# A perceiver block with a mixture of experts: the first overflow block is always processed, its preparation among the last experts' steps

## Chip, cores and metric

One Trainium2 chip, one core. The metric is the device time of one execution in microseconds (us), lower is better.

## The reference, cut to what matters

```
x = x + cross_attention(layernorm(x), ctx, mask)          # x: 16 x 64 x 512
x = x + self_attention(layernorm(x), w_q, w_k, w_v, w_o)  # 16 heads of 32
x = x + ffn(layernorm(x), ...)                            # 1024 tokens x 512

def ffn(x):                       # T = 1024 tokens, 32 experts, top 4
    w, sel = routing(x, gate_w)   # softmax weights of the 4 best experts, made to sum to 1
    cw_large[t, sel] += w         # T x 32
    cw_small[t, sel // 2] += w    # T x 16: two experts share one small expert
    large = sum_e (silu(x Wg[e])  * (x Wu[e])  * cw_large[:, e]) Wd[e]    # inner size 192
    small = sum_c (silu(x cWg[c]) * (x cWu[c]) * cw_small[:, c]) cWd[c]   # inner size 128
    return large + 0.05 * small
```

## The kernel before

The first half runs over 8 tiles of 128 tokens: cross attention, self attention, third layer norm, gate, and the choice of experts. The normed rows go to a scratch in DRAM (`xn_dram`), the sum so far goes to the output, and GpSimd scatters each token and its weight to the lists of its four experts (`list_dram`, a region of `REGION` entries for each expert).

The second half has one step for each of the E = 32 experts (0 to 31, written `experts(engine, step)` on every engine). An expert's step takes the first CAP = 208 tokens of its list. SyncE loads the list twice (`load_idx` for the gather, `load_back` for weights and the add) and the expert's weights (`load_gu`, `load_d`, and for each second expert `load_c`, `load_cd`). GpSimd gathers the tokens' rows from DRAM into `xg` (`gather_rows`) and at the end adds the expert's scaled rows to the output in DRAM (`add_rows`, two indirect transfers an expert; each add waits until the one before has landed, semaphore `added`). TensorE turns the rows (`turn_rows`), does the gate and up matmuls (`gate_up`, `pair_gate_up`) and the down matmuls (`down`). ScalarE and VectorE split rows and weights into a high and a low part (three float32r matmuls stand for one of float32), do silu and the product, and scale the result by the token's weight (`y_out`: block 0 of 128 tokens on ScalarE, the rest on VectorE). The engines run one to three steps apart: gather of expert e+3 beside the add of e-1, turning of e+1 ahead of gate and up of e, down of e-1 behind it.

Tokens of an expert beyond the 208th are overflow, in blocks of 128. VectorE works out, ahead of the first step, how many there are and for each block the expert, the pair and the list row (`meta_f`, `meta_i`, up to KMAX = 28 entries; `meta_ready` says they are there). After the last expert, each engine reads the count into a register and loops over the blocks (`overflow`, `block_c(k)`). A block is computed in plain float32, with the weights as they come from DRAM, in the buffers of even experts. Its steps are: list (`idx_c`) and weights on SyncE; gather on GpSimd; four transposes, gate and up (40 instructions), down (6) on TensorE; silu on ScalarE; copy of the turned rows (`xn1T`), products and scaling on VectorE; one add on GpSimd. GpSimd has the first block's gather already in step 30, ahead of `add_rows` of expert 29 (`first_of_c`), but SyncE loads that block's list only in `block_c`, after the last expert.

The order of work on each engine is that of the program; nothing plans it at run time.

Of the kernel before, what the change touches and what calls it, by code (L numbers as in the profile page):

```python
# [24 lines left out]
CREDIT = 2  # L25
# [23 lines left out]
def perceiver_moe(nc, x, ctx_in, mask, w_q, w_k, w_v, w_o, gate_w, Wg, Wu, Wd, cWg, cWu, cWd, out):  # L49
# [32 lines left out]
    with ExitStack() as stack:  # L82
# [255 lines left out]
        def experts(eng, step):  # L338

            step(Expert(0, 0))  # L340
            with eng.Fori(0, E // 4 - 1) as i:
                for m in range(1, 5):
                    step(Expert(i, m))
            for m in range(1, 4):
                step(Expert(E // 4 - 1, m))

        def overflow(eng, step):

            eng.wait_ge(meta_ready, 1)
            count = eng.value_load(meta_i[0:1, 0, 0:1], min_val=0, max_val=KMAX)  # L350
            with eng.If(count > 0):
                with eng.Fori(0, count) as k:
                    step(k)

        def settle(eng):

            eng.sem_inc(settled, 1)
# [11 lines left out]
        def chunks(ap, n):  # L369
            return ap.rearrange("p (c n) -> p c n", n=n)  # L370

        @block.sync
        def _(sp):
# [79 lines left out]
            def load_cd(x, q):  # L453
                sp.dma_start(raw_cd, cWd[bass.ds(x, 1)].rearrange("o i d -> (o i) d")).then_inc(q, DMA)
# [20 lines left out]

            def step(x):
                nxt, nxt2, nxt3, last = x.ahead(1), x.ahead(2), x.ahead(3), x.ahead(-1)
                if nxt3 is not None:
                    sp.wait_ge(sg["xT_full"], x.e + CREDIT)
                    load_idx(nxt3)  # L480
                if nxt2 is not None:
                    sp.wait_ge(sg["wlo_done"], x.e + 1 + CREDIT)
                    load_gu(nxt2.e, raw_gu[x.par], gu_loaded[x.par])
                    if x.first_of_pair:

                        load_c(nxt2.half, c_loaded)
                if nxt is not None:
                    if last is not None:
                        sp.wait_ge(sg["dlo_done"], x.e + CREDIT)
                    load_d(nxt.e, raw_d[nxt.par], d_loaded[nxt.par])  # L490
                    if nxt.first_of_pair:
                        load_cd(nxt.half, cd_loaded)
                load_back(x)

            experts(sp, step)

            def block_c(k):
                sp.wait_ge(sv["c_added"], k + 1)
                settle(sp)
                ek = sp.value_load(meta_i[0:1, 1, bass.ds(k, 1)], min_val=0, max_val=E - 1)  # L500
                ck = sp.value_load(meta_i[0:1, 2, bass.ds(k, 1)], min_val=0, max_val=E // 2 - 1)
                rk = sp.value_load(meta_i[0:1, 3, bass.ds(k, 1)], min_val=0, max_val=E * REGION - P)
                sp.dma_start(idx_c[:, :], list_dram[bass.ds(rk, P), :]).then_inc(sv["c_idx_loaded"], DMA)

                sp.wait_ge(sg["wlo_done"], E - 1 + CREDIT)
                load_gu(ek, raw_gu[0], sv["c_w_loaded"])
                load_c(ck, sv["c_w_loaded"])
                sp.wait_ge(sg["dlo_done"], E - 1 + CREDIT)
                load_d(ek, raw_d[0], sv["c_w_loaded"])
                load_cd(ck, sv["c_w_loaded"])  # L510

            overflow(sp, block_c)

# [3 lines left out]
        def _(pool):  # L517
# [108 lines left out]
            def step(x):  # L626
                if x.ahead(3) is not None:
                    gather_rows(x.ahead(3))
                else:
                    first_of_c(x)  # L630
                if x.ahead(-1) is not None:
                    add_rows(x.ahead(-1))

# [2 lines left out]
            def gather_c(k):  # L636
                pool.wait_ge(sv["c_idx_loaded"], (k + 1) * DMA)
                settle(pool)
                gather(xg[0][:, 0, :], idx_c[:, 0:1]).then_inc(sv["c_gathered"], DMA)
# [6 lines left out]
                pool.wait_ge(added, k * DMA + ADDED + (E * 2 + 1) * DMA)  # L646
                pool.sem_inc(sv["c_added"], 1)

            def first_of_c(x):

                if x.par == 1:
                    return
                pool.wait_ge(sg["xT_full"], x.e + 1 + CREDIT)
                with pool.If(count > 0):
                    gather_c(0)

            pool.wait_ge(meta_ready, 1)
            count = pool.value_load(meta_i[0:1, 0, 0:1], min_val=0, max_val=KMAX)
            pool.sem_inc(sv["c_added"], 1)
            experts(pool, step)  # L660
            add_rows(Expert(E // 4 - 1, 3))
            with pool.If(count > 0):
                add_c(0)
            with pool.If(count > 1):
                with pool.Fori(1, count) as k:
                    gather_c(k)
# [5 lines left out]
        def _(pe):  # L672
# [287 lines left out]
                if x.first_of_pair:  # L960
                    pair_gate_up(x)

            experts(pe, step)
            down(Expert(E // 4 - 1, 3))


            def block_c(k):
                pe.wait_ge(sv["c_gathered"], (k + 1) * DMA)
                for c in range(NC):
                    last = nc.tensor.transpose(tp[0][:, c * P:(c + 1) * P], xg[0][:, 0, c * P:(c + 1) * P], ident[:, :])  # L970
                last.then_inc(sv["c_xT_full"], 1)
                pe.wait_ge(sv["c_xT_done"], k + 1)
                pe.wait_ge(sv["c_w_loaded"], (k + 1) * (8 * DMA))
                for j in range(3):
                    for s in range(1 if j == 1 else 2):
                        for c in range(NC):
                            o = 2 * P if j else s * P
                            lhsT = raw_gu[0][:, c, o:o + P] if j < 2 else raw_c[:, s, c, :]
                            last = nc.tensor.matmul(g_bank[j][:, s * P:(s + 1) * P], lhsT, xn1T[:, c, :],
                                                    start=(c == 0), stop=(c == NC - 1))  # L980
                last.then_inc(sv["c_gu_done"], 1)
                pe.wait_ge(sv["c_mul_done"], k + 1)
# [3 lines left out]
                last.then_inc(sv["c_y_full"], 1)  # L986

            overflow(pe, block_c)

        @block.scalar  # L990
        def _(act):
# [160 lines left out]
                    pair_a_hi(x)  # L1152

            act.wait_ge(pads_zero, 1)
            experts(act, step)
            y_out(Expert(E // 4 - 1, 3))


            def block_c(k):
                act.wait_ge(sv["c_gu_done"], k + 1)  # L1160
                silu_large(P)
                nc.scalar.activation(act_g[:, 2, 0:P], g_bank[2][:, 0:P], ACT.Silu).then_inc(sv["c_silu_done"], 1)

            overflow(act, block_c)

        @block.vector
        def _(dve):
# [239 lines left out]

            meta_sc, meta_sc2 = sc[0:1, 0:KMAX, :], sc2[0:1, 0:KMAX, :]
            link(v.tensor_tensor(meta_sc, spread(cum[0:1, :], 1, KMAX), spread(ordi[:, :], 2, E), ALU.is_le))
            link(v.tensor_reduce(meta_f[:, 1, :], meta_sc, AX.X, ALU.add))  # L1410
            link(v.tensor_tensor(meta_sc2, meta_sc, spread(nblk[0:1, :], 1, KMAX), ALU.mult))
            link(v.tensor_reduce(meta_f[:, 2, :], meta_sc2, AX.X, ALU.add))

# [79 lines left out]
                    pair_multiply(x)  # L1493
                    pair_a_lo(x)

            experts(dve, step)
            y_out(Expert(E // 4 - 1, 3))

            def block_c(k):
                dve.wait_ge(sv["c_xT_full"], k + 1)
                v.tensor_copy(xn1T[:, :, :], chunks(tp[0], P)).then_inc(sv["c_xT_done"], 1)
                dve.wait_ge(sv["c_silu_done"], k + 1)
                v.tensor_tensor(act_a[:, 0, 0:P], act_g[:, 0, 0:P], g_bank[1][:, 0:P], ALU.mult)
                v.tensor_tensor(act_a[F2:P, 1, 0:P], act_g[F2:P, 1, 0:P], g_bank[0][F2:P, P:2 * P], ALU.mult)
                v.scalar_tensor_tensor(out=act_a[:, 2, 0:P], in0=act_g[:, 2, 0:P], scalar=SMALL_SCALE,
                                       in1=g_bank[2][:, P:2 * P], op0=ALU.mult, op1=ALU.mult).then_inc(
                                           sv["c_mul_done"], 1)
                dve.wait_ge(sv["c_y_full"], k + 1)  # L1510
                dve.wait_ge(sv["c_idx_loaded"], (k + 1) * DMA)
                dve.wait_ge(added, k * DMA + ADDED + E * 2 * DMA)
                v.tensor_scalar(y_sb[0][:, 0, :], y_bank[0][:, :], idx_c[:, 1:2].bitcast(F32), None,
                                ALU.mult).then_inc(sv["c_y_done"], 1)

            overflow(dve, block_c)

# [24 lines left out]
```

## Time and profile before

| | us |
|---|---|
| median of 3 runs | 629.35 (628.06 to 631.97) |
| the profiled execution | 628.32 |
| its span, first to last instruction | 626.3 |
| TensorE busy | 557.9 |
| VectorE busy | 409.5 |
| ScalarE busy | 293.2 |
| GpSimd busy | 253.1 |
| mean granted TensorE clock | 0.962 |

The span is what the trace sees; the 2.0 us between it and the time of that execution lie outside of the first and the last instruction. Busy times overlap, so they do not add up to the span.

### The profile page before, as it was taken

To read this page: it belongs to the slowest core of one execution; us is meant where nothing else is said; L and a number is where in the kernel's file an instruction comes from. 1 tells how busy PE (TensorE), PEld (TensorE's weight loads), DVE (VectorE), ACT (ScalarE), POOL (GpSimd) and SP (SyncE) were. 2 spreads that over 40 slices of the span, in tenths; PEclk is the share of its full clock that TensorE was granted. 3 is DMA by queue.
4 is the path that set the end of the run, shared out by engine and by line. 5 is a ranking of instruction groups with operands and counts; after the bars stand their busy time and mean duration, and the time that the engine had idled before them with its cause. 6 is when DMAs were issued, how large, how long until landed. Compare 5 with 4: busy or idle time off the path is not lost.

```text
span 626.3 us, 13892 instructions
## 1 busy us (share of the span) xinstructions
PE 557.9 (89%) x4734; PEld 480.2 (77%) x4735; DVE 409.5 (65%) x817; ACT 293.2 (47%) x487; POOL 253.1 (40%) x211
## 2 busy tenths in 40 slices
PE   3799999999999995139999999999999999999972
PEld 3485877868687673139999999999899899998961
DVE  2436566767676666756788658757887678875631
ACT  1333333323242321126768555747677676774510
POOL 5000012122121222451476566565765656656342
PEclk9899999999999999559999999999999999999987
DMA  9810321303111000655988998889888899778452
GB/s 247 228 59 19 104 82 41 120 2 119 53 66 52 2 35 35 185 147 148 237 213 229 203 260 218 211 176 266 221 206 218 196 258 250 203 214 195 104 123 27
DMA packets 94960, 93.54 MB, mean 149 GB/s; under 512 B 30589, under 2 KB 64381, under 8 KB 94928
## 3 DMA queue, kind: packets, MB, share of 16 engines
q1 hardware_dynamic: 81232, 76.26, 42.6%
q0 software_dynamic: 13696, 16.85, 14.0%
q8 instruction: 20, 0.33, 0.2%
q14 instruction: 12, 0.10, 0.1%
HBM read 85.66 MB, written 18.40 MB: 166 GB/s over the span
## 4 chain that ended last, share of the span: by engine, by line
PE 77%; DVE 5%; DMA 5%; issue 4%; ACT 4%; POOL 2%; SPq 1%; ACTq 0%; DVEq 0%; POOLq 0%
PE bank L948 12%; PE bank L910 11%; PE bank L743 9%; PE tpair L685 6%; PE bank L712 6%; PE bank L922 5%; PE pair L922 5%; PE pair L910 5%; PE bank L773 4%; PE bank L735 2%; DMA xn<-in_L_attn_w_k_dram 2%; PE pair L762 2%; PE bank L726 2%; PE tpair L884 2%; PE bank L792 1%
## 5 line engine op out<-in xcount | busy, mean ns | idle before, releaser
L610 POOL DMA_INDIRECT out_dram<-ctx_sb,back x64 | 124.7, 1949 | 111.3 <-DMA out_dram<-ctx_sb,back 56.5
L597 POOL DMA_INDIRECT ctx_sb<-xn_scratch,idx x64 | 72.3, 1130 | 34.2 <-issue 25.1
L520 POOL TENSOR_TENSOR rstd<-vare,neghalf 128x1 f32<-128x1 f32 x24 | 13.4, 560 | 161.3 <-DVE vare L1187 161.1
L910 PE MATMUL bank<-xT_hi,gu_hi 128*128 128x208 f32 x256 | 73.2, 286 | 4.4 <-DVE probs_buf L1443 4.4
L910 PE MATMUL bank<-xT_hi,gu_lo 128*128 128x208 f32 x256 | 70.8, 277 | 0.0
L910 PE MATMUL bank<-xT_lo,gu_hi 128*128 128x208 f32 x256 | 70.8, 276 | 0.0
L910 PEld LDWEIGHTS bank<-xT_hi,gu_hi 128*128 128x128 f32 x256 | 49.8, 194 | 5.4 <-DVE probs_buf L1443 4.3
L571 POOL DMA_INDIRECT list_scratch<-entry,slot x32 | 31.9, 998 | 48.5 <-issue 22.7
L910 PEld LDWEIGHTS bank<-xT_hi,gu_lo 128*128 128x128 f32 x256 | 49.8, 195 | 0.0
L910 PEld LDWEIGHTS bank<-xT_lo,gu_hi 128*128 128x128 f32 x256 | 49.8, 195 | 0.0
L884 PE MATMUL tpair<-ident,ctx_sb 128*128 128x128 f32 x128 | 27.7, 283 | 19.8 <-DMA ctx_sb<-xn_scratch,idx 19.8
L1427 DVE TENSOR_TENSOR gu_lo<-wqT,gu_hi 128x1536 fp32r<-128x1536 f32 x16 | 28.1, 1759 | 19.6 <-ACT cgu_hi L1093 19.4
L1427 DVE TENSOR_TENSOR dn_lo<-wvT,dn_hi 128x1024 fp32r<-128x1024 f32 x32 | 39.1, 1222 | 1.3 <-ACT cdn_hi L1120 0.7
L948 PE MATMUL bank<-dn_hi,aT_hi 128*128 128x512 f32 x98 | 39.0, 398 | 1.1 <-DVE aT_lo L1427 1.1
L1110 ACT ACTIVATE probs_buf<-pair 128x416 f32<-128x416 f32 x16 | 8.3, 517 | 66.6 <-PE bank L922 66.6
L1427 DVE TENSOR_TENSOR xT_lo<-tpair,xT_hi 128x832 fp32r<-128x832 f32 x32 | 32.6, 1019 | 8.9 <-ACT xT_hi L1086 8.9
L948 PE MATMUL bank<-dn_lo,aT_hi 128*128 128x512 f32 x98 | 38.4, 392 | 0.0
L1452 DVE SCALAR_TENSOR_TENSOR probs_buf<-probs_buf,bank 128x416 f32<-128x416 f32 x16 | 9.4, 588 | 43.4 <-ACT probs_buf L1110 43.4
L1086 ACT CAST xT_hi<-tpair 128x832 fp32r<-128x832 f32 x32 | 27.1, 848 | 19.3 <-PE tpair L885 19.1
L910 PE MATMUL pair<-xT_hi,gu_hi 128*128 128x208 f32 x128 | 35.1, 274 | 0.0
L910 PE MATMUL pair<-xT_lo,gu_hi 128*128 128x208 f32 x128 | 35.1, 274 | 0.0
L910 PE MATMUL pair<-xT_hi,gu_lo 128*128 128x208 f32 x128 | 35.1, 274 | 0.0
(226 smaller groups left out, 1542.9 us busy)
## 6 DMA issues: line engine op xcount, KB each, us to landing
wvT<-in_L_ffn_Wd_dram SPq DMA_DIRECT2D x33, 256.0 KB
wvT<-in_L_ffn_Wd_dram SPq DMA_DIRECT2D x66, 128.0 KB
ctx_sb<-in_ctx_dram SPq DMA_DIRECT2D x8, 1024.0 KB, 5.2
wqT<-in_L_ffn_Wg_dram SPq DMA_DIRECT2D x17, 384.0 KB
wqT<-in_L_ffn_Wu_dram SPq DMA_DIRECT2D x17, 384.0 KB
wkT<-in_L_ffn_Wg_dram SPq DMA_DIRECT2D x16, 384.0 KB
wkT<-in_L_ffn_Wu_dram SPq DMA_DIRECT2D x16, 384.0 KB
woT<-in_L_ffn_cWg_dram SPq DMA_DIRECT2D x17, 256.0 KB, 4.9
```

Of the source, the lines that this page charges most:

```text
L571: nc.gpsimd.indirect_dma_start(list_dram, bass.IndirectOffsetOnAxis(ap=slot[:, x.par, k:k + 1], axis=0), entry[:, x.par, k, :], None).then ...
L597: return nc.gpsimd.indirect_dma_start(dst, None, xn_dram, bass.IndirectOffsetOnAxis(ap=at, axis=0), bounds_check=B * S - 1, oob_is_err=False)
L610: return nc.gpsimd.indirect_dma_start(of, bass.IndirectOffsetOnAxis(ap=at, axis=0), src, None, bounds_check=B * S - 1, oob_is_err=False, c ...
L685: last = nc.tensor.transpose(dst, src, ident[0:size, 0:size])
L712: last = nc.tensor.matmul(dst, lhsT[:, c, :], rhs[:, c, :], start=(c == 0), stop=(c == NC - 1))
L743: last = nc.tensor.matmul(dst[:, ec * P:(ec + 1) * P], wT[w][:, dc, ec * P:(ec + 1) * P], xn2T[:, dc, :], start=(dc == 0), stop=(dc == NC ...
L884: nc.tensor.transpose(rows_ps[:, c, 0:P], xg[x.par][:, 0, c * P:(c + 1) * P], ident[:, :])
L910: last = nc.tensor.matmul(dst, lhsT(pw, c), xT[px][:, c, x.par, :], start=(c == 0 and n == 0), stop=(c == NC - 1 and n == 2))
L922: last = nc.tensor.matmul(pair_bank[s], cw[pw][:, s, c, :], xT[px][:, c, :, :].rearrange("p a n -> p (a n)"), start=(c == 0 and n == 0), s ...
L948: last = nc.tensor.matmul(y_bank[blk][:, :], lhsT, rhs, start=(n == 0), stop=(n == len(terms) - 1))
L1086: copy(xT[0][:, :, x.par, :], rows_ps[:, :, 0:CAP]).then_inc(sg["xhi_done"], 1)
L1427: return v.tensor_tensor(dst_of(parts[1]), src, plain(dst_of(parts[0])), ALU.subtract)
```

## The change

With the change every engine processes overflow block 0 without looking at the count, and the loop runs from block 1 only. Block 0's parts have places of their own:

- SyncE: its list load in step 30, ahead of that step's other loads; its weights in step 31, ahead of the last `load_back`.
- GpSimd: its gather in step 30 without a branch; its add after the last expert's add, without a branch.
- TensorE: its transposes after step 31 and ahead of the last expert's `down`; its gate and up behind that; then a wait for the last expert's first scaling, then its down.
- ScalarE: its silu after the last expert's scaling.
- VectorE: the copy of its rows ahead of the last expert's scaling; products behind it; its own scaling waits for the adds up to expert 30 (before: up to expert 31).
- VectorE, ahead of the experts: one more operation on the table of blocks, a minimum with E - 1, so that the expert's number is valid where there is no overflow.

```
-            with eng.If(count > 0):
-                with eng.Fori(0, count) as k:
+            with eng.If(count > 1):
+                with eng.Fori(1, count) as k:
                     step(k)
...
             def step(x):
                 nxt, nxt2, nxt3, last = x.ahead(1), x.ahead(2), x.ahead(3), x.ahead(-1)
+                if nxt2 is None and nxt is not None:
+                    sp.wait_ge(meta_ready, 1)
+                    load_idx_c(0)
                 if nxt3 is not None:
...
+                else:
+                    load_weights_c(0)
                 load_back(x)
...
                 if x.ahead(3) is not None:
                     gather_rows(x.ahead(3))
-                else:
-                    first_of_c(x)
+                elif x.par == 0:
+                    pool.wait_ge(sg["xT_full"], x.e + 1 + CREDIT)
+                    gather_c(0)
...
             add_rows(Expert(E // 4 - 1, 3))
-            with pool.If(count > 0):
-                add_c(0)
+            add_c(0)
...
+            experts(pe, step)
+            turn_c(0)
+            down(Expert(E // 4 - 1, 3))
+            gate_up_c(0)
+            pe.wait_ge(sg["y0_done"], E + CREDIT)
+            down_c(0)
+
+            def block_c(k):
+                turn_c(k)
+                gate_up_c(k)
+                down_c(k)
...
+            experts(act, step)
+            y_out(Expert(E // 4 - 1, 3))
+            block_c(0)
             overflow(act, block_c)
...
-            link(v.tensor_reduce(meta_f[:, 1, :], meta_sc, AX.X, ALU.add))
+            link(v.tensor_reduce(meta_f[:, 3, :], meta_sc, AX.X, ALU.add))
+            link(v.tensor_scalar(meta_f[:, 1, :], meta_f[:, 3, :], float(E - 1), None, ALU.min))
...
+            experts(dve, step)
+            rows_c(0)
+            y_out(Expert(E // 4 - 1, 3))
+            multiply_c(0)
+            dve.wait_ge(added, ADDED + (E - 1) * 2 * DMA)
+            y_out_c(0)
```

`load_idx_c`, `load_weights_c`, `turn_c`, `gate_up_c`, `down_c`, `rows_c`, `multiply_c` and `y_out_c` are the parts of the old `block_c` of their engines, cut apart and otherwise unchanged, but for VectorE's wait named above.

## Rows read from the trace of the kernel before

**Rows 1.** The page's first line: the span.
```profile
span 626.3 us, 13892 instructions
```

**Rows 2.** The list of transfers: target<-source, queue, count, size, median us to landing.
```profile
wvT<-in_L_ffn_Wd_dram SPq DMA_DIRECT2D x33, 256.0 KB
...
ctx_sb<-xn_scratch,idx_c POOLq DMA_INDIRECT x1, 7.5
```

**Rows 3.** The chain of waits from 560 us: start us, us, what.
```profile
590.08 2.06 DMA idx_c<-list_scratch
...
597.99 3.94 PE bank L948 x16
601.93 1.81 issue
603.74 0.59 DVE ctx_sb L1477
...
604.97 0.70 DVE xn1T L1503
...
605.79 3.27 PE bank L979 x16
609.06 3.10 PE pair L979 x24
612.18 0.05 ACT probs_buf L1097
...
619.01 1.55 POOL out_dram L610
```

**Rows 4.** GpSimd in order of time, 585 to 612 us: start, us, instruction, [idle before].
```profile
585.85 1.55 POOL L610 DMA_INDIRECT out_dram<-ctx_sb,back  x1 [0.30 <-issue]
593.08 1.41 POOL L597 DMA_INDIRECT ctx_sb<-xn_scratch,idx_c  x1 [5.67 <-DMA idx_c<-list_scratch]
594.80 1.58 POOL L610 DMA_INDIRECT out_dram<-ctx_sb,back  x1 [0.31 <-issue]
596.68 1.76 POOL L610 DMA_INDIRECT out_dram<-ctx_sb,back  x1 [0.30 <-issue]
604.63 1.55 POOL L610 DMA_INDIRECT out_dram<-ctx_sb,back  x1 [6.19 <-DVE ctx_sb L1477]
606.49 1.42 POOL L610 DMA_INDIRECT out_dram<-ctx_sb,back  x1 [0.30 <-issue]
610.43 1.55 POOL L610 DMA_INDIRECT out_dram<-ctx_sb,back  x1 [2.52 <-DMA out_dram<-ctx_sb,back]
```

**Rows 5.** SyncE's queue: a wait from 560 us on, then issues in order of time.
```profile
SPq L445 <- DVE dn_lo L1427: 11.9, 1, 11.9
...
581.60 4.87 SPq L463 DMA_DIRECT2D back<-list_scratch  x2
...
590.63 0.82 SPq L441 DMA_DIRECT2D wqT<-in_L_ffn_Wg_dram  x1
...
595.10 0.55 SPq L454 DMA_DIRECT2D woT<-in_L_ffn_cWd_dram  x1
```

**Rows 6.** TensorE in order of time, 597 to 612 us.
```profile
597.99 0.50 PE L948 MATMUL bank<-dn_hi,aT_hi 128*128 128x512 f32 x1 [1.07 <-DVE aT_lo L1427]
...
601.75 0.60 PE L970 MATMUL tpair<-ident,ctx_sb 128*128 128x128 f32 x4
...
610.20 1.95 PE L979 MATMUL pair<-xn1T,woT 128*128 128x128 f32 x16
```

**Rows 7.** Windows: stretch, length, busy time of each engine, granted clock, DMA share, GB/s.
```profile
606.80:607.80 1.00, 1.00 (x7) 1.00 (x7) 0.00 (x0) 0.00 (x0) 1.00 (x1) 0.50 1.03 121
...
609.80:610.80 1.00, 1.00 (x11) 1.00 (x11) 0.00 (x0) 0.00 (x0) 0.37 (x1) 1.00 0.00 0
...
612.20:617.20 5.00, 2.84 (x6) 1.06 (x6) 0.87 (x3) 1.07 (x4) 1.42 (x1) 1.00 0.46 62
```

**Rows 8.** VectorE at the first expert, in order of time.
```profile
274.43 1.02 DVE L1427 TENSOR_TENSOR xT_lo<-tpair,xT_hi 128x832 fp32r<-128x832 f32 x1 [0.81 <-ACT xT_hi L1086]
```

More of the change, by code:

```diff
@@ L492, in step, with load_idx_c, load_weights_c @@
                         load_cd(nxt.half, cd_loaded)
+                else:
+                    load_weights_c(0)
                 load_back(x)
[L495 to L499, printed above, removed]
+            def load_idx_c(k):
+                rk = sp.value_load(meta_i[0:1, 3, bass.ds(k, 1)], min_val=0, max_val=E * REGION - P)
+                sp.dma_start(idx_c[:, :], list_dram[bass.ds(rk, P), :]).then_inc(sv["c_idx_loaded"], DMA)
+            def load_weights_c(k):
                 ek = sp.value_load(meta_i[0:1, 1, bass.ds(k, 1)], min_val=0, max_val=E - 1)
                 ck = sp.value_load(meta_i[0:1, 2, bass.ds(k, 1)], min_val=0, max_val=E // 2 - 1)
-                rk = sp.value_load(meta_i[0:1, 3, bass.ds(k, 1)], min_val=0, max_val=E * REGION - P)
-                sp.dma_start(idx_c[:, :], list_dram[bass.ds(rk, P), :]).then_inc(sv["c_idx_loaded"], DMA)
                 sp.wait_ge(sg["wlo_done"], E - 1 + CREDIT)
@@ L510, in block_c @@
                 load_cd(ck, sv["c_w_loaded"])
+            experts(sp, step)
+            def block_c(k):
+                sp.wait_ge(sv["c_added"], k)
+                settle(sp)
+                load_idx_c(k)
+                load_weights_c(k)
             overflow(sp, block_c)
@@ L647, in add_c @@
                 pool.sem_inc(sv["c_added"], 1)
[L649 to L653, printed above, removed]
-                with pool.If(count > 0):
-                    gather_c(0)
             pool.wait_ge(meta_ready, 1)
             count = pool.value_load(meta_i[0:1, 0, 0:1], min_val=0, max_val=KMAX)
-            pool.sem_inc(sv["c_added"], 1)
             experts(pool, step)
             add_rows(Expert(E // 4 - 1, 3))
-            with pool.If(count > 0):
-                add_c(0)
+            add_c(0)
             with pool.If(count > 1):
@@ L961, in step, with turn_c @@
                     pair_gate_up(x)
-            experts(pe, step)
-            down(Expert(E // 4 - 1, 3))
-            def block_c(k):
+            def turn_c(k):
                 pe.wait_ge(sv["c_gathered"], (k + 1) * DMA)
@@ L971, in block_c, with gate_up_c @@
                 last.then_inc(sv["c_xT_full"], 1)
+            def gate_up_c(k):
                 pe.wait_ge(sv["c_xT_done"], k + 1)
@@ L981, in block_c, with down_c @@
                 last.then_inc(sv["c_gu_done"], 1)
+            def down_c(k):
                 pe.wait_ge(sv["c_mul_done"], k + 1)
@@ L986, in block_c @@
                 last.then_inc(sv["c_y_full"], 1)
+            experts(pe, step)
[4 more added lines that the diff above has]
+            down_c(0)
+            def block_c(k):
+                turn_c(k)
+                gate_up_c(k)
+                down_c(k)
             overflow(pe, block_c)
@@ L1154, in _ @@
             act.wait_ge(pads_zero, 1)
-            experts(act, step)
-            y_out(Expert(E // 4 - 1, 3))
             def block_c(k):
@@ L1494, in step, with rows_c, multiply_c @@
                     pair_a_lo(x)
-            experts(dve, step)
-            y_out(Expert(E // 4 - 1, 3))
-            def block_c(k):
+            def rows_c(k):
                 dve.wait_ge(sv["c_xT_full"], k + 1)
                 v.tensor_copy(xn1T[:, :, :], chunks(tp[0], P)).then_inc(sv["c_xT_done"], 1)
+            def multiply_c(k):
                 dve.wait_ge(sv["c_silu_done"], k + 1)
@@ L1509, in block_c, with y_out_c @@
                                            sv["c_mul_done"], 1)
+            def y_out_c(k):
                 dve.wait_ge(sv["c_y_full"], k + 1)
                 dve.wait_ge(sv["c_idx_loaded"], (k + 1) * DMA)
-                dve.wait_ge(added, k * DMA + ADDED + E * 2 * DMA)
                 v.tensor_scalar(y_sb[0][:, 0, :], y_bank[0][:, :], idx_c[:, 1:2].bitcast(F32), None,
                                 ALU.mult).then_inc(sv["c_y_done"], 1)
+            experts(dve, step)
[4 more added lines that the diff above has]
+            y_out_c(0)
+            def block_c(k):
+                rows_c(k)
+                multiply_c(k)
+                y_out_c(k)
             overflow(dve, block_c)
```

## Prediction

> **What bounds the kernel now.** I read the page first, then the list of transfers, and then only the end of the kernel, since the diff touches nothing before the expert steps but one small VectorE instruction. The page gives the span [rows 1]. The list of transfers shows 33 loads of Wd's large part for 32 experts [rows 2]: on this data there is exactly one overflow block, so the loop over blocks runs once before the change, and after it the loop body never runs. The work is the same in both kernels; only its place differs.
>
> The chain of waits of the last 30 us [rows 3] shows the reader where one block costs time. TensorE does the last expert's output from 597.99 to 601.93 [rows 3]. It then stands still until 605.79, because the block's transposed rows must be copied by VectorE, and VectorE is stuck in the last expert's own output scaling: that waits for expert 29's add to land, runs at 603.74, and only then do VectorE's loop entry and its copy at 604.97 follow. After that comes a chain in which nothing overlaps: 40 matmul instructions (605.79 to 612.18), silu, products, down matmuls, scaling, and the add issued at 619.01. From there to the end of the span are 7.3 us.
>
> The GpSimd rows [rows 4] show why expert 29's add is late. GpSimd's order is add 28, block gather, add 29, add 30. The gather is issued at 593.08, after a wait for its list, and add 29 stands behind it at 594.80. The rows of SyncE's queue [rows 5] show the source: the list's load goes out at 590.08 [rows 3], after the loop entry and three register reads that start only when the last expert's list load is out (581.60 plus 4.87 = 586.47). So 3.6 us of SyncE work are on the path to the gather, and the weights follow behind.
>
> **The change, part by part.**
>
> *List load, moved.* It goes ahead of the Wd load of step 30. SyncE waited 11.9 us there for VectorE's release [rows 5], so one register read and one issue (all three reads, the loop entry and the branch together took 3.6 us) hide in it. If that cover were gone, they would delay a Wd load that ScalarE needs much later. Cost nothing. The list took 2.06 us to land before [rows 3], so it is there before GpSimd needs it.
>
> *Weights, moved.* SyncE reaches them right after the list load that was issued at 581.60. With two register reads, bounded above by the 3.6 us, the first weight load goes out by 585.8; the last was issued 4.5 us after the first before (590.63, 595.10), so by 590.3, and adding the 0.55 us of that issue by 590.9. Before, they had certainly landed by 605.79, 10.1 us after their last issue, when the matmuls used them without waiting. The same bound gives 601.0 now, still ahead of 601.93. Queued behind them on SyncE is the last expert's list load: before at 586, now near 590 to 591; the output scaling that wants it comes after 600. Cost nothing, with some 3 us of cover even if it lands as slowly as the gather (7.5 us [rows 2]).
>
> *Gather, moved.* GpSimd's branch is gone, the list is there, so the gather starts when add 28's issue ends: 585.85 + 1.55 = 587.40, plus the 0.3 us seen between issues (594.80 + 1.58 to 596.68): 587.7 instead of 593.08. With 7.5 us to land, which was seen beside the weight burst [rows 2], it lands at 595.2.
>
> *Row turning, moved ahead of the last expert's down matmuls.* This adds a wait on TensorE with the whole end of the kernel behind it. TensorE is idle for 1.07 us before 597.99, waiting for VectorE's last difference [rows 6], that is from 596.92. The four transposes (0.60 us at 601.75 before [rows 6]) fit in that pause if the rows have landed by about 597.4. By 595.2 they have, with 2.2 us to spare. Cost nothing. VectorE then copies the block's rows (0.70 us) after expert 30's scaling, before 600, while TensorE is in the down matmuls.
>
> *The wait of 3.86 us, removed.* Gate and up of the block now start when the down matmuls end: 601.93 instead of 605.79. Gain 3.86 us.
>
> *The clock.* The windows [rows 7] show a granted clock of 0.50 (1.2 GHz) from 606.80 on and of 1.00 (2.4 GHz) again by 609.80, all of it soon after the 3.86 us pause. After the 2.1 us pause for silu and products it stayed at 1.00 (row 612.20 to 617.20). Without the long pause there is no reason for the drop; the idle time left before is 1.07 us, partly filled by transposes. The 16 instructions at full clock took 1.95 us [rows 6]; with 0.275 us of pipeline in the last one that is 0.112 us each, so 40 take 39 x 0.112 + 0.275 = 4.64 us instead of 6.39. Gain 1.75 us; bounds 0 (it drops anyway) and 1.75. I take 1.75.
>
> *The rest of the chain* from the last of these matmuls to the add's issue (612.18 to 619.01, 6.83 us) is the same instructions in the same order. Silu and products cannot be reached by the other waits: the last expert's scalings are done by then.
>
> *The added minimum* on VectorE is one operation on 28 numbers, about 0.2 us, ahead of the first expert. VectorE stood idle for 0.81 us soon behind it [rows 8], waiting for ScalarE. Cost nothing, at most 0.2 us.
>
> *Sum.* The add goes out at 601.93 + 4.64 + 6.83 = 613.40 instead of 619.01: 5.6 us less. The profiled execution took 628.32 us, so it would take 622.7. That execution is 1.0 us below the median of the runs shown, 629.35; by the same difference the median becomes 623.7.
>
> *The second chain that could become the bound* is GpSimd's: add 29, 30, 31, each waiting for the one before to land, then the block's add. Add 29 starts when add 28 has landed. In quiet, an issue end to the next dependent issue is 2.5 us (606.49 + 1.42 = 607.91 to 610.43); beside the weight burst it was 6.2 us (596.68 + 1.76 = 598.44 to 604.63) [rows 4]. From 587.40 that is 589.9 to 593.6. Its issue takes 3.6 us, then 2.5 to 6.2 more: add 30 at 599.5 (its data are ready near 598.6, plus 0.9 us of GpSimd's reaction) to 603.4. Then 5.8 us a round (604.63 to 610.43): add 31 at 605.3 to 609.2, the block's add from 611.1 to 615.0. The weights now move before 596, so I take the earlier half: not the bound.
>
> **The rivals.**
>
> *A. The adds' chain binds* (chance 0.15). At its late end the block's add goes out at 615.0 instead of 613.4: 4.0 us less than before, 625.3. For it: the weight burst now lies beside adds 28 and 29. Against it: 1.7 us or more of slack from the middle on.
>
> *B. The clock drops anyway* (0.12). Then 3.9 us are gained, 625.5. For it: the drop came with a delay, inside the busy stretch. Against it: no pause over 1.1 us precedes.
>
> *C. The gather lands late, and the new wait holds the last expert back; slower than before* (0.05, with its mild form of 1 to 3 us lost another 0.08, at 625 to 626.5). Mechanism: the gather shares the DMA engines with 2 MB of weights. If it lands at G after 597.4, the down matmuls move to G + 0.6; once TensorE's pause from 596.9 is like the 3.86 us one, the slow clock comes back too and the 1.75 us are gone. Gain and loss balance at G + 0.6 - 597.99 = 3.86, G about 601.2; at 604 the time would be near 632. It takes a landing of 13.5 us or more after 587.7; the one seen took 7.5. The Trainium skill, page "DMA: Bandwidth & Descriptors", section "SWDGE vs HWDGE vs iDMA", says that each DMA engine serves the transfers from GpSimd and those from SyncE in turn; by that rule the burst slows the gather but cannot shut it out, which is what the 7.5 us row shows as well. The page "TensorE: Matmul & The Clock Gate", section "HAM oscillation", has a long wait for a transfer pay the slow clock anew each time; the drop after 605.8 agrees.
>
> *D. The block does not come off the path* (0.03): some resource I do not see holds gate and up back, as if weights landed after 604; 1 us gained or less, 628.5.
>
> **How the numbers follow.** The forecast case holds 0.57: 623.7, from 622.5 to 624.8 with the scatter of the runs and the quarter microseconds in starts and ends. Range: it must take in A, B and mild C, and reaches down for an ending a microsecond or so better than the sum: 621.5 to 627.0. About 1% (6.3 us) is what a measurement tells from no change here; the forecast is 0.9%, just inside, so of its own 0.57 some 0.27 fall below 623.06; A, B, mild C and D are within 1%; C proper is slower by over 1% in about half its cases. Faster 0.28, same 0.69, slower 0.03.
>
> **What would show it.** In the changed kernel: the gather issued near 588 and add 29 near 591 to 594; four transposes ahead of the last down matmuls, which still start near 598; the 40 matmul instructions following them with no gap, in about 4.6 us, at a granted clock of 1.00; the block's add near 613.4, released by VectorE's scaling and not by a landing add. The prediction is wrong if the down matmuls start later, if the last scalings wait for add 29 beyond 602, or if the end of the add chain names a transfer as releaser.

## Result and profile after

| | before | after |
|---|---|---|
| median | 629.26 (20 runs) | 626.28 (20 runs) |
| ratio | | 0.9951, 95% interval 0.9931 to 0.9972 |
| profiled execution | 628.32 | 624.80 |
| its span | 626.3 | 622.7 |
| mean granted TensorE clock | 0.962 | 0.964 |

The change is worth 0.5%, 3.1 us (1.8 to 4.3), where 5.6 were forecast. The sign and the range held, and the size was a little over half of the forecast. The ratios here and below leave out the executions that took over 1.5% longer than the fastest of their kernel.

GpSimd after the change, in order of time, against [rows 4]:

```profile
583.33 3.10 POOL L622 DMA_INDIRECT out_dram<-ctx_sb,back  x1 [6.45 <-DVE ctx_sb L1495]
586.74 1.54 POOL L622 DMA_INDIRECT out_dram<-ctx_sb,back  x1 [0.31 <-issue]
588.58 1.10 POOL L609 DMA_INDIRECT ctx_sb<-xn_scratch,idx_c  x1 [0.30 <-issue]
595.59 1.57 POOL L622 DMA_INDIRECT out_dram<-ctx_sb,back  x1 [5.91 <-DMA out_dram<-ctx_sb,back]
597.47 1.87 POOL L622 DMA_INDIRECT out_dram<-ctx_sb,back  x1 [0.30 <-issue]
602.63 1.55 POOL L622 DMA_INDIRECT out_dram<-ctx_sb,back  x1 [3.30 <-ACT ctx_sb L1153]
604.49 1.42 POOL L622 DMA_INDIRECT out_dram<-ctx_sb,back  x1 [0.30 <-issue]
608.40 1.55 POOL L622 DMA_INDIRECT out_dram<-ctx_sb,back  x1 [2.49 <-DMA out_dram<-ctx_sb,back]
610.33 1.42 POOL L622 DMA_INDIRECT out_dram<-ctx_sb,back  x1 [0.37 <-issue]
615.39 1.55 POOL L622 DMA_INDIRECT out_dram<-ctx_sb,idx_c  x1 [3.65 <-DMA out_dram<-ctx_sb,back]
```

The gather stands where it was forecast (588.58, with a start that is 0.9 us later, see below), but the reader should look at the last row: the block's add was released by a landing add, not by VectorE. The chain of waits after the change says the same, and gives the length of each landing. Against [rows 3], which ran through TensorE, this one runs through nothing but adds from 583 us to the end:

```profile
586.74 7.86 DMA out_dram<-ctx_sb,back
...
597.47 4.20 DMA out_dram<-ctx_sb,back
...
604.49 2.94 DMA out_dram<-ctx_sb,back
...
610.33 4.22 DMA out_dram<-ctx_sb,back
```

TensorE after the change (against [rows 6]) did all that was forecast of it: the four transposes fit into the pause, the last down matmuls follow VectorE's last difference as before, and gate and up follow them without a gap, 40 instructions in 4.63 us (602.66 to 605.34 + 1.95):

```profile
597.66 0.60 PE L970 MATMUL tpair<-ident,ctx_sb 128*128 128x128 f32 x4
598.89 0.50 PE L951 MATMUL bank<-dn_hi,aT_hi 128*128 128x512 f32 x1 [0.62 <-DVE aT_lo L1445]
...
602.66 1.95 PE L982 MATMUL bank<-xn1T,wqT 128*128 128x128 f32 x16
604.45 1.06 PE L982 MATMUL pair<-xn1T,wqT 128*128 128x128 f32 x8
605.34 1.95 PE L982 MATMUL pair<-xn1T,woT 128*128 128x128 f32 x16
```

SyncE's queue after the change (against [rows 5]): the block's list goes out in SyncE's idle time, the Wd load behind it is not late (0.9 us later than before, as the whole end is), and the eight weight loads lie beside adds 28.

```profile
569.94 0.35 SPq L503 DMA_DIRECT2D idx_c<-list_scratch  x1
580.96 0.33 SPq L445 DMA_DIRECT2D wvT<-in_L_ffn_Wd_dram  x1
...
584.41 0.63 SPq L441 DMA_DIRECT2D wqT<-in_L_ffn_Wg_dram  x1
...
589.82 0.70 SPq L454 DMA_DIRECT2D woT<-in_L_ffn_cWd_dram  x1
```

**A common landmark.** The changed kernel's experts run 0.7 to 0.9 us later in its profiled execution, which is put down to GpSimd's scatters and not to the change (see the end of this text). To compare ends, I count from ScalarE's last cast of turned rows, which neither kernel's block touches; the first row is of before, the second of after:

```profile
579.97 0.85 ACT L1086 CAST xT_hi<-tpair 128x832 fp32r<-128x832 f32 x1
```
```profile
580.86 0.84 ACT L1104 CAST xT_hi<-tpair 128x832 fp32r<-128x832 f32 x1
```

From there to the block's add it is 39.04 us before and 34.53 after, and 7.3 us from that add's issue to the span's end in both. So the end of the kernel became 4.5 us shorter in these two executions, 1.1 less than the sum said. TensorE's side, which is its matmuls with the silu, products and scaling that hang on them, kept to the sum: VectorE's last scaling starts at 612.43 and takes 0.75 us, and with the 0.9 us from a scaling's end to the issue (618.13 to 619.01 before) the add could have gone out at 614.1, 33.2 us behind the landmark. The adds' chain let it go 1.3 us later.

### The profile page after: what moved, and what is told of

The parts are those of the page before. It is cut to its first block, busy times and chain, and to the rows that moved or that the text cites. A ratio compares the mean times of both kernels' runs of the same rounds, so it can differ in the third digit from the quotient of the medians.

```text
span 622.7 us, 13871 instructions
## 1 busy us (share of the span) xinstructions
PE 557.6 (90%) x4734; PEld 479.6 (77%) x4735; DVE 409.6 (66%) x818; ACT 293.1 (47%) x487; POOL 250.6 (40%) x211
## 4 chain that ended last, share of the span: by engine, by line
PE 75%; DMA 8%; DVE 5%; issue 4%; ACT 4%; POOL 2%; SPq 1%; ACTq 0%; POOLq 0%; DVEq 0%
PE bank L951 12%; PE bank L913 11%; PE bank L746 9%; PE tpair L688 6%; PE bank L715 6%; PE bank L925 5%; PE pair L925 5%; PE pair L913 5%; PE bank L776 4%; DMA out_dram<-ctx_sb,back 3%; DMA xn<-in_L_attn_w_k_dram 2%; PE bank L738 2%; PE pair L765 2%; PE bank L729 2%; PE tpair L887 2%
## 5 line engine op out<-in xcount | busy, mean ns | idle before, releaser
L609 POOL DMA_INDIRECT ctx_sb<-xn_scratch,idx x64 | 70.3, 1099 | 35.2 <-issue 25.7
```

The costliest lines, as they stand in the source:

```text
L609: return nc.gpsimd.indirect_dma_start(dst, None, xn_dram, bass.IndirectOffsetOnAxis(ap=at, axis=0), bounds_check=B * S - 1, oob_is_err=False)
```

## Experiments

All were timed in five rounds beside the kernel before. "To the add" is the time from the landmark to the block's add in the one profiled execution of each; the ratio is taken as above. Each kernel has one profile, so a single number of the last column carries what one execution differs from the next: e1 has the changed kernel's end, instruction for instruction, and its 35.51 us are 1.0 more.

| | ratio to before | interval | to the add, us |
|---|---|---|---|
| before | 1 | | 39.04 |
| after | 0.9951 | 0.9931 to 0.9972 | 34.53 |
| e1_no_min | 0.9962 | 0.9930 to 0.9993 | 35.51 |
| e2_no_last_add | 1.0019 | 0.9991 to 1.0048 | 34.71 |
| e3_weights_after_add28 | 0.9961 | 0.9930 to 0.9992 | 34.82 |
| e4_weights_split | 0.9927 | 0.9897 to 0.9957 | 34.68 |
| f1_before_filled | 0.9996 | 0.9967 to 1.0025 | 38.97 |
| f2_after_filled | 0.9911 | 0.9873 to 0.9949 | 34.52 |
| f3_before_list_early | 0.9953 | 0.9930 to 0.9977 | 35.64 |
| f4_turn_copy_behind | 0.9940 | 0.9913 to 0.9966 | 37.98 |
| g1_add28_first_filled | 0.9921 | 0.9881 to 0.9961 | 34.04 |
| g2_no_weight_loads | 0.9922 | 0.9888 to 0.9957 | 34.49 |
| g3_split_filled | 0.9899 | 0.9862 to 0.9935 | 33.16 |
| g4_longer_turn | 0.9941 | 0.9908 to 0.9973 | 35.87 |

**e1_no_min: is it the added operation?**

```
-            link(v.tensor_reduce(meta_f[:, 3, :], meta_sc, AX.X, ALU.add))
-            link(v.tensor_scalar(meta_f[:, 1, :], meta_f[:, 3, :], float(E - 1), None, ALU.min))
+            link(v.tensor_reduce(meta_f[:, 1, :], meta_sc, AX.X, ALU.add))
```

> The changed kernel without the added minimum with E - 1 on VectorE. Theory 1 (the missing 2.5 us went to the chain of adds at the end, and to GpSimd's scatters, which took 0.8 us longer in the profiled run): the same time as the changed kernel within 0.3 us, some 626 us, and VectorE's first weight difference 0.2 us earlier, with the first expert's rows still coming from the gather. Theory 2 (the added operation delays the first expert's weights and so all 32 experts): 0.8 us less than the changed kernel.

0.9962: no gain over the changed kernel's 0.9951, though the runs alone leave room for the 0.8 us of theory 2 (the difference of the two ratios is 0.7 us more, give or take 2.4). The rows decide it. In the changed kernel VectorE stands idle for 1.67 us behind its first weight differences, waiting for ScalarE's cast of the first rows, so 0.2 us more in front of them delay nothing:

```profile
275.10 1.02 DVE L1445 TENSOR_TENSOR xT_lo<-tpair,xT_hi 128x832 fp32r<-128x832 f32 x1 [1.67 <-ACT xT_hi L1104]
```

**f3_before_list_early: which part brings the gain?** The kernel before, with one thing moved.

```
+                if nxt2 is None and nxt is not None:
+                    sp.wait_ge(meta_ready, 1)
+                    load_idx_c(0)
...
-            overflow(sp, block_c)
+            with sp.If(n > 0):
+                weights_c(0)
+            with sp.If(n > 1):
+                with sp.Fori(1, n) as k:
+                    block_c(k)
```

> The kernel before with only the block's list load moved to step 30 (and so its gather, which waits for it); weights, turning, copy and the loops of the other engines as before. Theory 1 (the late list held add 29, and add 29 held VectorE's last scaling and with it the copy): add 29 goes out 4 to 5 us earlier, the last scaling runs when the last down matmuls end, near 602, the copy near 603.3, gate and up near 604.1 or 1.7 us earlier than before, at full clock (1.75 us more). The weights go out near 590 and meet add 29: its landing slows to 5 us or so. Block's add 2 to 3.5 us earlier than before; the rest of the changed kernel's gain is the copy ahead of the scaling. Theory 2 (it is the early turning and copy that bring the gain): within 1 us of before.

0.9953: by the runs it can't be told from the changed kernel (0.1 us more, give or take 2.0). In the profiles it has 3.4 of the 4.5 us. GpSimd's rows of f3 show how:

```profile
588.36 1.10 POOL L611 DMA_INDIRECT ctx_sb<-xn_scratch,idx_c  x1 [0.30 <-issue]
590.79 1.57 POOL L624 DMA_INDIRECT out_dram<-ctx_sb,back  x1 [1.34 <-DMA out_dram<-ctx_sb,back]
...
602.71 1.55 POOL L624 DMA_INDIRECT out_dram<-ctx_sb,back  x1 [8.60 <-ACT ctx_sb L1149]
...
616.27 1.55 POOL L624 DMA_INDIRECT out_dram<-ctx_sb,idx_c  x1 [4.53 <-DVE ctx_sb L1527]
```

Add 29 goes out 4 us earlier than in [rows 4], add 30 1.9 us earlier (2.6 against the landmark). The weight burst still lies beside add 29's landing there. Theory 1 holds: the early list frees the chain. The 1.1 us to the changed kernel are about the size of what one execution differs from the next, so what the other moves add is not settled.

**f4_turn_copy_behind: are the new places of transposes and copy worth anything?**

```
-            turn_c(0)
             down(Expert(E // 4 - 1, 3))
+            turn_c(0)
...
-            rows_c(0)
             y_out(Expert(E // 4 - 1, 3))
+            rows_c(0)
```

> The changed kernel with the four transposes behind the last expert's down matmuls and the copy behind VectorE's last scaling, the old places; list, gather and weights stay early. Gate and up start 1.7 to 2.0 us later (near 604.4 in the changed kernel's time). Chain theory: 1.3 us of that were slack, so the block's add goes out 0.4 to 0.7 us later: 0.5 us more than the changed kernel. Without slack in the chain: 1.8 us more.

0.9940: nothing lost that the runs can tell. With both intervals taken together it lies between 2.8 us less and 1.4 us more than the changed kernel, so it speaks against the 1.8 us without slack and not against 0.5. Its one profiled execution was 3.5 us behind to the add. Add 29 came late in it (8.8 us behind the end of add 28's issue), so VectorE's last scaling waited for its landing, the copy stood behind that scaling, and TensorE paused for 2.4 us and then did gate and up in 6.4 us, for the most part at half clock (granted 0.50 from 606 to 609):

```profile
604.15 2.52 PE L982 MATMUL bank<-xn1T,wqT 128*128 128x128 f32 x16 [2.44 <-DVE xn1T L1517]
```

Add 31 went out 29.90 us behind the landmark instead of 27.54, so 2.4 of the 3.5 us are the adds' own. The rest shows what the early copy is good for: it takes a late add out of TensorE's way. The ratio gives no sign that this is the usual course, and one profile can't say how often it is.

**g4_longer_turn: has TensorE slack?** The changed kernel with `fill_pause(9)` ahead of `gate_up_c(0)`, where

```
+            def fill_pause(n):
+                for _ in range(n):
+                    nc.tensor.transpose(tp[1][:, 0:P], ident[:, :], ident[:, :])
```

> The changed kernel with 9 more transposes of the identity (1.0 us at full clock) between the last expert's down matmuls and the block's gate and up. They lengthen TensorE's chain by 1.0 us and nothing else. Theory 1 (the chain of adds is the bound, with 1.3 us of slack on TensorE's side): within 0.2 us of the changed kernel, the block's add still released by add 31's landing. Theory 2 (TensorE's chain is the bound): 1.0 us more.

0.9941, no loss by the ratio; but with both intervals taken together the runs allow 1.8 us over the changed kernel, so they don't decide between the theories. The profiled execution was not as either theory expected: the down matmuls ran at half clock and the add went out 1.3 us later than in the changed kernel, released by VectorE:

```profile
609.33 3.46 PE L991 MATMUL bank<-wvT,probs_buf 128*128 128x512 f32 x4 [2.23 <-DVE probs_buf L1530]
```
```profile
610.00:612.40 2.40, 2.40 (x4) 1.00 (x3) 0.00 (x0) 0.00 (x0) 0.62 (x1) 0.50 0.65 103
```
```profile
615.58 1.55 POOL L622 DMA_INDIRECT out_dram<-ctx_sb,idx_c  x1 [4.96 <-DVE ctx_sb L1538]
```

The terms add up. The six down matmuls took 4.5 us instead of 2.8, and 33.2 us on TensorE's side of the changed kernel, 1.0 for the filler and 1.7 for the clock make 35.9; 35.87 were measured. So TensorE has some slack, and filler and half clock together use it up.

**f1_before_filled: is the clock term real?** The kernel before, with `fill_pause(26)` behind the block's transposes.

> The kernel before with 26 more transposes of the identity into an unused half of the transpose banks, behind the block's own four transposes, so that TensorE works through its 3.4 us pause ahead of the block's gate and up. Nothing else waits for them. Clock term as predicted: the 40 matmul instructions take 4.6 us instead of 6.4, 1.75 us less than before. If the clock drops in some executions only, or in another place instead, less: 0 to 1 us.

0.9996: nothing. The rows of f1 show why. Gate and up did run at full clock, 4.73 us instead of 6.39, but the clock fell in the down matmuls instead (four of them 3.53 us, granted 0.50). All six took 4.54 us instead of 2.84, which is the whole saving of 1.7 us. And a second bound stood behind: add 31 landed at 617.67 by the chain of waits, as the last down matmul ended at 617.46, so VectorE's scaling could not have started before 617.7 at full clock either.

```profile
602.60 3.00 PE L970 MATMUL tpair<-ident 128*128 128x128 f32 x26
606.05 2.05 PE L985 MATMUL bank<-xn1T,wqT 128*128 128x128 f32 x16 [0.45 <-DVE xn1T L1509]
...
612.92 3.53 PE L991 MATMUL bank<-wvT,probs_buf 128*128 128x512 f32 x4 [2.14 <-DVE probs_buf L1513]
```
```profile
617.70 0.75 DVE L1519 TENSOR_SCALAR ctx_sb<-bank,idx_c 128x512 f32<-128x512 f32 x1 [4.83 <-DMA out_dram<-ctx_sb,back]
```
```profile
613.51 4.16 DMA out_dram<-ctx_sb,back
```
```profile
613.30:616.50 3.20, 3.20 (x5) 1.27 (x4) 0.00 (x0) 0.00 (x0) 1.42 (x1) 0.50 0.72 88
```

**g2_no_weight_loads: is the burst what slows the adds?** The changed kernel without `load_weights_c(0)` and without the wait for it.

> The changed kernel without the block's eight weight loads (its matmuls read what expert 30 left, so the block's rows are computed with other weights). Theory 1 (the weight burst slows the landing of add 28 or 29 and with it the chain): add 29 goes out right behind the gather, 4 to 5 us earlier, add 30 when its data are ready, 1 to 2 us earlier, and the block's add is released by VectorE's scaling, 1.3 us earlier than in the changed kernel. Theory 2 (the adds land slowly by themselves): add 29 starts 7 us behind the end of add 28's issue as before, and the time stays.

GpSimd and TensorE of g2:

```profile
586.49 1.55 POOL L620 DMA_INDIRECT out_dram<-ctx_sb,back  x1 [0.30 <-issue]
...
590.66 1.57 POOL L620 DMA_INDIRECT out_dram<-ctx_sb,back  x1 [1.21 <-DMA out_dram<-ctx_sb,back]
...
600.19 1.55 POOL L620 DMA_INDIRECT out_dram<-ctx_sb,back  x1 [6.22 <-DVE ctx_sb L1494]
...
615.11 1.55 POOL L620 DMA_INDIRECT out_dram<-ctx_sb,idx_c  x1 [5.86 <-DVE ctx_sb L1531]
```
```profile
609.26 2.40 PE L990 MATMUL bank<-wvT,probs_buf 128*128 128x512 f32 x4 [2.23 <-DVE probs_buf L1523]
611.46 1.92 PE L990 MATMUL bank<-woT,probs_buf 128*128 128x512 f32 x2
```

Without the burst it is 2.6 us from the end of add 28's issue to add 29 (588.04 to 590.66) instead of 7.3 (588.28 to 595.59). Add 30 then goes out as soon as its data are there. The other profiles say the same of this stretch: with the burst beside add 28 it took 5.8 to 8.8 us (e1, e2, f2, f4, g4), with the burst behind it 2.6 to 2.9 (e3, f3, g1). The burst is the cause of the slow landing. What it costs at the end isn't shown: the block's add is released by VectorE, as expected, but not 1.3 us earlier. The down matmuls took 4.1 us instead of 2.8, since the clock fell in them, and 33.2 + 1.3 us are the 34.49 measured. The ratio, 0.9922, can't be told from the changed kernel's.

**e3, e4: the burst in other places.** e3 puts the weights behind `load_back(31)` and a wait for adds 28; e4 issues gate and up weights in step 30 and the down weights in step 31.

```
e3:
+                if nxt is None:
+                    sp.wait_ge(added, ADDED + (E - 3) * 2 * DMA)
+                    load_weights_c(0)
```
```
e4, step 30, ahead of the last expert's Wd load:
+                if nxt2 is None and nxt is not None:
+                    load_gate_up_c(0)
```

> The changed kernel with the block's weights issued only when expert 28's adds have landed. If the weight burst is what made add 28 take 6.3 us from its last issue to its landing (quiet: near 2 us), add 28 lands 3 to 4 us earlier, and so does the start of add 29; add 29 then meets the burst and takes 4 to 5 us instead of 2.3. The weights land near 600 to 602, just in time. Chain theory: the block's add goes out 1 us earlier to 1 us later. If the burst is not the cause, add 28 keeps its 6.3 us, the weights come at 604 or later and the kernel loses 2 us or more.

> The changed kernel with the gate and up weights of the block (1.25 MB of 2.0) issued in step 30, near 579, ahead of the last expert's Wd load, and only the down weights in step 31. Chain theory with the burst as its cause: less traffic beside add 28, which lands 1 to 3 us earlier; the block's add is then released by VectorE and goes out 1.3 us earlier: 1.3 us less than the changed kernel. If the burst does not matter: no change.

In e3, add 29 went out at 588.68, right behind the gather; its landing then met the burst, and add 30 was issued at 598.46, still 2.0 us earlier than in the changed kernel against the landmark. The down matmuls ran at half clock, in 4.45 us, and took the gain: 33.2 + 1.6 us are the 34.82 measured, inside what the chain theory gave. e4 missed its 1.3 us. Add 28 came late (585.80, 7.1 us behind the landmark instead of 2.5), and the adds still were the bound. The burst beside add 27 is at most a part of that: add 28 went out late in f1 (5.6 us) and g1 (4.6) too, with no weight load of the block near add 27. In f1, g1 and e4 alike add 27's issue ended 0.3 us behind the landmark, and from there to add 28 it was 5.3, 4.3 and 6.8 us. So 1.5 to 2.5 us are left for the burst, and why add 27 was late stays open. The rows of add 28 are those of f1 and e4:

```profile
585.98 1.97 POOL L610 DMA_INDIRECT out_dram<-ctx_sb,back  x1 [5.34 <-DMA out_dram<-ctx_sb,back]
```
```profile
585.80 1.57 POOL L630 DMA_INDIRECT out_dram<-ctx_sb,back  x1 [6.82 <-ACT ctx_sb L1161]
```

The ratios, 0.9961 and 0.9927, cannot be told from the changed kernel's. GpSimd and TensorE of e3:

```profile
588.68 1.57 POOL L623 DMA_INDIRECT out_dram<-ctx_sb,back  x1 [1.17 <-DMA out_dram<-ctx_sb,back]
...
598.46 1.55 POOL L623 DMA_INDIRECT out_dram<-ctx_sb,back  x1 [6.47 <-DMA out_dram<-ctx_sb,back]
```
```profile
607.30 3.60 PE L992 MATMUL bank<-wvT,probs_buf 128*128 128x512 f32 x4 [2.23 <-DVE probs_buf L1525]
```

**e2_no_last_add: the chain one link shorter.** `add_rows` of expert 31 is left out.

> The changed kernel without the two adds of expert 31 (its rows are left out of the output); the block's add waits for expert 30's adds only. Theory 1 (chain of adds is the bound): the block's add is released by VectorE's scaling and goes out 1.3 us earlier or more (the profiled execution had 0.8 us from scaling to issue, 613.2 + 0.9 = 614.1 instead of 615.4); VectorE's last scaling still waits for add 30 if that lands late, 0.8 us of that. So 1.3 to 2 us less than the changed kernel. Theory 2 (something else holds the end): no change within 0.3 us.

1.0019, a miss for both theories, and of no use as a test. VectorE did release the block's add, and the clock fell in the down matmuls (34.71 us are 33.2 + 1.5). But the closing wait of the engines for each other, which SyncE's waits show, took 6.7 us instead of 2.3. Why it is longer here stays open. The first row is of the changed kernel, the second of e2:

```profile
SPq L82 <- PEq L82: 2.3, 1, 2.3
```
```profile
SPq L82 <- PEq L82: 6.7, 1, 6.7
```

**f2, g1, g3: TensorE kept busy through the pause ahead of the down matmuls**, with `fill_pause(16)` between up and down: f2 on the changed kernel, g1 on e3, g3 on e4.

> The changed kernel with 16 more transposes of the identity between the block's up matmuls and its down matmuls, so that TensorE works through the 2.2 us pause for silu and products. Theory 1 (part of the executions run the down matmuls at half clock, as two of the five kernels profiled so far did, 1.2 to 1.7 us each; but in the others the chain of adds is the bound): 0.3 to 1 us less than the changed kernel. Theory 2 (the clock does not matter behind the change, the chain of adds hides it): no change.

> The changed kernel with the block's weights issued only when expert 28's adds have landed, and with 16 more transposes of the identity between the block's up and down matmuls. In the profile of the first of these edits alone add 29 went out right after the gather and add 31 2 us earlier against the last expert's rows than in the changed kernel, but the down matmuls ran at half clock and VectorE's scaling became the bound. Theory 1 (the chain of adds and the clock of the down matmuls take turns as the bound): both gone, the block's add goes out 1.3 us earlier than in the changed kernel, against the last rows: 33.2 us behind ScalarE's last row cast instead of 34.5. Theory 2 (the end is set by something else): no change against the changed kernel.

> The changed kernel with the block's gate and up weights issued in step 30, and with the 16 transposes of the identity. In the profile of the split alone the burst moved ahead of add 28 and delayed that one; the chain ended as in the changed kernel. Theory 1: as the changed kernel or up to 0.7 us less, since the chain still is the bound and the warm down matmuls are hidden by it. Theory 2 (the clock of the down matmuls is the bound on average): 1 us less than the changed kernel.

In all three profiled executions the down matmuls ran at full clock. f2's add is still released by a landing (34.52 us, as the changed kernel); its ratio of 0.9911 is lower, but the two intervals overlap, so its theories are not decided. g1's gate and up waited 0.66 us for the last weight load, so its 34.04 us are 0.8 more than expected. g3 has the lowest time of all: 0.9899, and 33.16 us to the add, which is TensorE's side at full clock and 1.4 us less than the changed kernel, more than either theory gave it. GpSimd of g3:

```profile
592.69 1.57 POOL L630 DMA_INDIRECT out_dram<-ctx_sb,back  x1 [2.84 <-DMA out_dram<-ctx_sb,back]
...
600.57 1.55 POOL L630 DMA_INDIRECT out_dram<-ctx_sb,back  x1 [4.57 <-DVE ctx_sb L1509]
...
614.17 1.55 POOL L630 DMA_INDIRECT out_dram<-ctx_sb,idx_c  x1 [4.45 <-DVE ctx_sb L1546]
```

Both bounds moved together here, which neither the burst's place alone (e4) nor the filler alone did in a profile. Its interval just touches the changed kernel's (0.9935 and 0.9931), and add 28 was not late in this execution as it was in e4's, so how much of its gain is the split and how much the filler is not settled. It is also the lowest of twelve ratios, so a part of its lead can be luck.

## Why the prediction was half right

**Right: the causes at the start of the chain.** The list's late load held the gather, the gather held add 29; [rows 4, 5] were read rightly, and f3 shows that this one edit brings most of the gain, 3.4 of 4.5 us in the profiles and all that the runs can tell. TensorE's side of the sum held to 0.2 us. The costs of the list load, of the load behind the weights, of the transposes ahead of the last down matmuls and of the minimum were nothing, as said. Rival C (late rows) did not happen: TensorE's transposes ran at 597.66.

**Wrong: "so I take the earlier half: not the bound".** This is the step that failed. Rival A, given 0.15, is what happened: the adds' chain bound the end, and its 625.3 was nearer to the measured 626.3 than the forecast. The range of the second chain, 611.1 to 615.0 in the time of the kernel before, did take in what came, 615.39 less the later start of 0.9, that is 614.5; the reason for the earlier half, that the weights now move before 596, left out that add 28 lands in that very stretch. Term by term: from add 28's last issue to add 29 it was 7.3 us (at most 6.2 were taken), from add 29's last issue to add 30 3.3 (2.5 to 6.2 were taken), and the last round, from add 31 to the block's add, took 7.0 us (608.40 to 615.39) where 5.8 were taken from the round before it. With 5.8 the add would have gone out at 614.2, with VectorE's scaling; this term alone is the 1.1 us between the forecast 614.3 (613.40 plus 0.9) and 615.39.

**Wrong: "Weights, moved: cost nothing".** That part looked at TensorE and at the load behind the weights, where it held. But the burst now lay beside add 28, and without it add 29 goes out 4.7 us earlier (g2). How much of that reaches the end no run shows: the clock fell in g2 and e3, and in g1 gate and up waited for the loads. In the changed kernel's profile it can't be more than the 1.3 us between the adds and TensorE's side.

**Left out: the adds' chain of the kernel before.** The sum never worked it out, though the gain is measured from there. Add 31 had its last issue at 612.36:

```profile
612.36 1.42 POOL L610 DMA_INDIRECT out_dram<-ctx_sb,back  x1 [0.37 <-issue]
```

With the 4.2 us that this landing took in f1 and in the changed kernel, it was there near 616.6, an estimate, and VectorE's last scaling, which waits for it, started at 617.37. So TensorE was the bound before, by 0.8 us only. What the profiles gained is what the adds gained. Add 31 went out 30.46 us behind the landmark before and 27.54 after, 2.9 us earlier. From there to the block's add 8.58 us became 6.99, 1.6 less: by the estimate 0.8 are TensorE's lead, and 0.8 are VectorE's scaling (0.76 us), which no longer stands between add 31's landing and the block's add. That comes from the line of the diff that the sum did not price, the wait for the adds up to expert 30 instead of 31. Together the two make the 4.5 us. No run puts the old wait back into the changed kernel, so this share is read from rows and not shown by an experiment.

**Partly right: the clock.** It did stay at full speed in gate and up. But taking the long pause away is not the end of it. [rows 7] show the clock full behind the 2.1 us pause for silu and products; behind the same pause, of 2.1 to 2.2 us, it fell in the down matmuls of e2, e3, f1, g2 and g4, and stayed full in the changed kernel, e1, e4, f3 and f4. Where it fell, the six matmuls took 1.3 to 1.7 us more. With the pause filled it stayed full in three of three (f2, g1, g3). The page "TensorE: Matmul & The Clock Gate" of the Trainium skill, section "HAM oscillation", ties the slow clock to a long wait each time; these rows agree that it comes behind a pause, and in them a 2.2 us pause was enough in some executions and not in others. What decides between them stays open. Rival B was put as "drops anyway" in gate and up, with no thought of the down matmuls.

**Open: 4.5 us in two profiled executions, 3.1 (1.8 to 4.3) over the runs.** The clock explains little of it: in the changed kernel's own profile TensorE's side is 1.3 us ahead of the adds, so a fall in the down matmuls costs the end at most 0.4 us. Two other things are at least as large. e1, with the same end, was 1.0 us slower to the add. And the stretch from GpSimd's first gather to the landmark, which no edit here was meant to shorten or lengthen, took from 309.8 to 314.2 us in the fourteen profiles. The gap lies within such differences and was not settled.

## What to carry to other kernels

When an edit shortens one chain at the end of a kernel, work out every chain that meets it in the kernel *before* as well: if a serial chain of transfers ends within a microsecond of the compute, as here, the gain is little more than what that chain gains. A burst of weight loads moved out of the way of one dependent transfer lands beside another; look for the place where the chain has slack. And take a few profiles before believing a clock term, since the clock fell behind a 2.2 us pause here in some executions and not in others.

## What was not expected of the hardware

- A landing beside 2 MB of weight loads: 7.3 us from the end of an add's issue to the next expert's add, 2.6 without them (after, g2). The page "DMA: Bandwidth & Descriptors" of the Trainium skill, section "SWDGE vs HWDGE vs iDMA", has both kinds served in turn; the rows agree that the adds are slowed and not shut out.
- GpSimd's issues of the same indirect transfer differ between executions: the last four list scatters ahead of the first expert took 0.96 us each before, two of them 1.25 and 1.51 us after. They stand ahead of the first gather, which started 0.67 us later (268.93 instead of 268.26), and the landmark came 0.9 us later. e2, f2, f3, f4, g2, g3 and g4 have such long ones too, of 1.25 us or more; e1, e3, e4 and f1 do not, and g1's longest took 1.10. No edit here goes with it. The rows are the third scatter of after and of before:

```profile
262.07 1.51 POOL L583 DMA_INDIRECT list_scratch<-entry,slot  x1 [0.30 <-issue]
```
```profile
261.92 0.95 POOL L571 DMA_INDIRECT list_scratch<-entry,slot  x1 [0.30 <-issue]
```
